# Experts' rows turned by VectorE from quarter gathers, instead of by TensorE from whole rows

### What is the reference?

```python
xn = _layernorm(x, axis=-1)
# attention, one head of 1024
Q = xn @ Wq.T + bq;  K = xn @ Wk.T + bk;  V = xn @ Wv.T + bv
attn = softmax(Q @ K.T * D ** -0.5)
# experts: each row goes through the one of 8 with the highest score
scores = einsum('bsh,eh->bse', x, gate_w)
onehot = one_hot(argmax(scores), 8)
expert_out = einsum('bsh,efh->bsef', x, expert_w)          # here x is xn
ffn = xn + einsum('bsef,bse->bsf', expert_out, onehot)
out = x + attn @ V + ffn
```

### What does the change do?

The gather of a tile's 128 rows of 1024 becomes four gathers of 128 quarter rows of 256. Quarter k takes, for 32 rows of the tile, the four quarters of each to the four groups of 32 partitions (index list perm4), so that a VectorE transpose by squares of 32x32 gives a quarter of xgT; the host lays the weights out in the matching order. Quarters go round seven places (xq). VectorE turns a tile at the start of the step in which TensorE did so before, ahead of its other work of the step, and writes xgT itself; TensorE's transposes and ScalarE's copy are gone. GpSimd issues quarter 4n + 7 + k in half step half(n) + k, once the place's tile has been turned, and the first seven in step 123. The routing is spread over 17 parts from step 102 instead of 12 from step 106, with the new list at its end, and the gate's units run slightly faster (7/6 a step instead of 9/8). MB goes from 9 to 8: block 8's row maximum and row sum are done by VectorE and no more by TensorE.

The diff, cut:

```diff
--- before.py
+++ after.py
@@ -22,13 +22,15 @@
 NP = 16 * NB
 FIN = NP - 4
 BD = 8
-MB = 9
+MB = 8
+SLOTS = 7
 LEAD = 20
 NX = 39
-R0 = 106
-C0 = R0 + 19
+R0 = 102
+C0 = 125
 SKIP = 65536.0
-ROUTE_AT = {R0 + s: k for k, s in enumerate((0, 3, 4, 5, 6, 7, 8, 9, 10, 11, 12, 15))}
+ROUTE_AT = {R0 + s: k for k, s in enumerate((0, 1, 4, 5, 7, 8, 9, 10, 11, 12, 13, 14,
+                                         15, 16, 17, 19, 20))}
 G0 = -2
 
 
@@ -39,7 +41,7 @@
 
 def units_before(c):
 
-    return min(4 * NT, min(8, (c + LEAD) // 2) + max(0, c - G0) * 9 // 8)
+    return min(4 * NT, min(8, (c + LEAD) // 2) + max(0, c - G0) * 7 // 6)
 
 
 EARLY = (14, 16, 18, 20, 22, 24, 26, 28, 30, 27, 29, 31)
@@ -156,7 +158,6 @@
     tri = at("tri_s", [128, 256], BF16, RT + 10368)
 
     We = at("We", [128, 8 * D], BF16, ZB)
-    xg = at("xg", [128, D], BF16, ZB + 16384)
     xgT = at("xgT", [128, D], BF16, ZB + 18432)
     ye = at("ye", [128, 2 * D], F32, ZB + 20480)
 
@@ -180,6 +181,10 @@
     ub = at("ub", [128, 8], BF16, SB + 2752)
     mx = at("mx", [128, 2], F32, SB + 2784)
     M4 = at("M4", [128, 8], F32, SB + 2784)
+    xq = [at(f"xq{k}", [128, 256], BF16, o) for k, o in enumerate(
+        [ZB + 16384 + 512 * k for k in range(4)] + [SB + 1280, SB + 3040, SB])]
+    perm4 = [at("perm4a", [128, 96], U32, SB + 3552),
+             at("perm4b", [128, 60], U32, SB + 512)]
     X4 = at("X4", [128, 32], F32, SB + 2912)
     cqL = at("cqL", [32, 128], F32, SB + 768)
     linv = at("linv", [128, 2], F32, SB + 2816)
@@ -518,12 +522,15 @@
                     bounds_check=w_rows, oob_is_err=False
                 ).then_inc(ld_w[h], 16)
 
-            def gather_x(n):
-                if n >= 1:
-                    g.wait_ge(t_xT, n)
+            xnb4 = s_xnb.rearrange("r (a f) -> (r a) f", a=4)
+
+            def gather_q(q):
+                if q >= SLOTS:
+                    g.wait_ge(v_xT, (q - SLOTS) // 4 + 1)
+                idx = perm4[0][:, q:q + 1] if q < 96 else perm4[1][:, q - 96:q - 95]
                 g.indirect_dma_start(
-                    xg[:], None, s_xnb, bass.IndirectOffsetOnAxis(perm[:, n:n + 1], 0)
-                ).then_inc(ld_xg, 16)
+                    xq[q % SLOTS][:], None, xnb4, bass.IndirectOffsetOnAxis(idx, 0)
+                ).then_inc(ld_xq[q % SLOTS], 16)
 
             def scatter_y(n):
                 g.wait_ge(a_y, 2 * n + 2)
@@ -540,8 +547,10 @@
             issued = 0
             for c in range(-LEAD, LAST + 1):
                 for h in (2 * c - 1, 2 * c):
-                    if h in T_AT and T_AT[h] + 1 < NX:
-                        gather_x(T_AT[h] + 1)
+                    for k in range(4):
+                        n = T_AT.get(h - k)
+                        if n is not None and SLOTS + 4 * n + k < 4 * NX:
+                            gather_q(SLOTS + 4 * n + k)
                     if h in H0_AT and H0_AT[h] + 1 < NX:
                         gather_w(H0_AT[h] + 1, 0)
                     if h in H1_AT and H1_AT[h] + 1 < NX:
@@ -556,16 +565,19 @@
                 n = 6 + (c - 1) // 4
                 if c % 4 == 1 and 6 <= n < 32:
                     cast_w(n)
-                if c == R0 + 16:
+                if c == R0 + 19:
                     g.wait_ge(v_perm, 1)
+                    g.wait_ge(t_inv, 1)
+                    g.wait_ge(cw, 16 * 32)
+                    gather_w(0, 0)
+                    gather_w(0, 1)
+                if c == R0 + 21:
                     for p in range(4):
                         g.wait_ge(st_xnb[p], 16 * 8)
                     g.wait_ge(ld_z, 32)
-                    gather_x(0)
                     g.wait_ge(v_perm, 2)
-                    g.wait_ge(cw, 16 * 32)
-                    gather_w(0, 0)
-                    gather_w(0, 1)
+                    for q in range(SLOTS):
+                        gather_q(q)
                     base_stored(NT - 1)
                 if c % 16 == 0 and 16 <= c < NP:
                     owed += [(c // 16 - 1, 0), (c // 16 - 1, 1)]
@@ -753,11 +765,11 @@
 
             def row_sums(b):
 
-                if b <= 8 or b == NB:
-                    v.wait_ge(t_l, min(b, 9))
+                if b < MB or b == NB:
+                    v.wait_ge(t_l, min(b, MB))
                     v.reciprocal(linv[:], pM[:, 0:2]).then_inc(v_l, 1)
                     return
-                v.wait_ge(v_accf, b - BD)
+                v.wait_ge(v_accf, b - BD) if b > BD else v.wait_ge(p_fold, BD)
                 across(acc[:, 0:256], Alu.add)
                 v.reciprocal(M4[0:32, :], M4[0:32, :])
                 v.drain()
@@ -811,69 +823,58 @@
...
-                if k in (7, 8, 9, 10):
-                    s = slice(8 * (k - 7), 8 * (k - 7) + 8)
+                if k in (10, 11, 12, 13):
+                    s = slice(8 * (k - 10), 8 * (k - 10) + 8)
                     v.tensor_tensor(A3[:, s, :], last(rr[:, s], 128), mid(I128, 8),
                                     op=Alu.is_equal).then_inc(v_inv, 1)
...
@@ -890,6 +891,41 @@
                     v.tensor_scalar(w3[:, :, 1], et, P2, 1.0, op0=Alu.add, op1=Alu.add)
                     v.drain()
                     v.sem_inc(v_perm, 1)
+                if k == 15:
+                    v.wait_ge(t_inv, 1)
+                    v.tensor_copy(t39[:, 0:78], pE[:, 0:78])
+                    v.drain()
+                    v.tensor_scalar(dm, hi, 0.0, SP1, op0=Alu.is_equal, op1=Alu.mult)
+                    v.scalar_tensor_tensor(lo, hi, 128.0, lo, op0=Alu.mult, op1=Alu.add)
+                    v.drain()
+                    v.scalar_tensor_tensor(lo, lo, -128.0, dm, op0=Alu.add, op1=Alu.add)
+                    v.drain()
+                    v.tensor_copy(perm[:], lo)
+                if k == 16:
+                    p4 = cpr[:, 0:156].rearrange("p (n g) -> p n g", g=4)
+                    for g in range(4):
+                        for q in range(4):
+                            v.tensor_copy(p4[32 * q:32 * q + 32, :, g],
+                                          lo[32 * g:32 * g + 32, :])
+                    v.drain()
+                    for half4, cols in zip(perm4, (slice(0, 96), slice(96, 156))):
+                        v.tensor_scalar(half4[:], cpr[:, cols], 4.0, A128, op0=Alu.mult,
+                                        op1=Alu.add)
+                    v.drain()
+                    v.sem_inc(v_perm, 1)
+
+            xT4 = xgT[:].rearrange("p (c g t) -> p g c t", c=8, g=4)
+
+            def turn_x(n):
+
+                if n >= 1:
+                    v.wait_ge(t_H, 2 * n)
+                for k in range(4):
+                    q = 4 * n + k
+                    v.wait_ge(ld_xq[q % SLOTS], 16 * (q // SLOTS + 1))
+                    op = v.transpose(xT4[:, k],
+                                     xq[q % SLOTS][:].rearrange("p (c i) -> p c i", c=8))
+                op.then_inc(v_xT, 1)
 
             def psum(G):
 
@@ -897,7 +933,7 @@
                 o = 1024 * ((2 * G) % LEAD)
                 P0, P1 = ringP[:, o:o + 512], ringP[:, o + 1024:o + 1536]
                 if G % 8 == 0:
-                    v.wait_ge(t_l if G <= 64 else v_l, G // 8)
+                    v.wait_ge(v_l, G // 8)
                     v.tensor_tensor(acc[:], P0, P1, op=Alu.add).then_inc(v_sum, 1)
                 else:
                     v.drain()
@@ -910,6 +946,9 @@
                                     op=Alu.add).then_inc(v_accf, 1)
 
             for c in range(-LEAD, LAST + 1):
+                for h in (2 * c, 2 * c + 1):
+                    if h in T_AT:
+                        turn_x(T_AT[h])
                 if c % 16 == 14 and 0 <= c < NP:
                     row_sums(c // 16 + 1)
                 first = c in SUB_AT and SUB_AT[c] % 8 == 0
@@ -1064,12 +1103,6 @@
                                         (gq % 2) * 4096 + (h + 1) * 2048]
                                     ).then_inc(st_Q[gq % 2], 16)
 
-            def evict_x(n):
-                a.wait_ge(t_xT, n + 1)
-                if n >= 1:
-                    a.wait_ge(t_H, 2 * n)
-                a.copy(xgT[:], pEb[:]).then_inc(a_xT, 1)
-
             def evict_y(n, h):
                 a.wait_ge(t_H, 2 * n + h + 1)
                 if n >= 2 and h == 0:
@@ -1313,17 +1344,14 @@
                                               start=False, stop=(c == NP - 1 and kt == 1))
                 lm.then_inc(t_l, 1)
 
-            def turn_xg(n):
-                t.wait_ge(ld_xg, 16 * (n + 1))
-                t.wait_ge(a_y, 2 * n) if n else t.wait_ge(v_perm, 1)
-                for dc in range(8):
-                    tr = t.transpose(pEb[:, dc * 128:(dc + 1) * 128],
-                                     xg[:, dc * 128:(dc + 1) * 128], identb[:])
-                tr.then_inc(t_xT, 1)
-
             def expert(n, h):
                 t.wait_ge(ld_w[h], 16 * (n + 1))
-                t.wait_ge(a_xT, n + 1) if h == 0 else t.wait_ge(a_y, 2 * n + 1)
+                if h == 0:
+                    t.wait_ge(v_xT, n + 1)
```

(52 more changed lines are left out.)

### What did one profiled run look like?

How to read it: one execution, slowest core, us unless ns; L and a number is a source line. 1 busy time by engine, 2 the same in 40 slices (tenths; PEclk the granted TensorE clock), 3 DMA queues, 4 the chain that set the end, 5 groups by cost and what they waited for, 6 DMA issues and landing times.

```text
span 1356.8 us, 24530 instructions; the slowest of 8 cores (1352.3 to 1356.9 us)
## 1 busy us (share of the span) xinstructions
PE 1322.0 (97%) x8612; PEld 819.1 (60%) x8750; DVE 879.6 (65%) x1378; ACT 572.7 (42%) x767; POOL 437.2 (32%) x395
## 2 busy tenths in 40 slices
PE   6999999999999999999999999999999999999997
PEld 2455444467666666666666666666666666666653
DVE  3798688767787887878878643645454444545363
ACT  4666243434443444444443243434343343434342
POOL 1011000002543545435452424333432433333431
PEclk9999999999999999999999999999999999999999
DMA  9998668852487767677562244474646465663546
GB/s 213 282 258 182 165 194 222 250 186 79 109 158 169 136 138 169 122 183 127 140 142 36 74 75 100 98 146 80 138 73 139 79 141 86 124 133 63 79 66 129
DMA packets 59051, 185.99 MB, mean 137 GB/s; under 512 B 15569, under 2 KB 15953, under 8 KB 56338
## 3 DMA queue, kind: packets, MB, share of 16 engines
q0 software_dynamic: 28768, 86.29, 39.0%
q1 hardware_dynamic: 25984, 83.40, 18.8%
q10 hardware_dynamic: 4178, 14.72, 3.1%
HBM read 202.70 MB, written 87.29 MB: 214 GB/s over the span
## 4 chain that ended last, share of the span: by engine, by line
PE 91%; DMA 3%; DVE 2%; issue 1%; ACT 1%; DVEq 1%; ACTq 0%; POOL 0%; SPq 0%; POOLq 0%
PE pS L1260 30%; PE pO L1277 30%; PE pE L1328 9%; PE pO L1241 5%; PE pO L1159 4%; PE pS L1241 3%; PE pS L1159 2%; PE pO L1217 2%; PE pO L1260 1%; PE pE L1320 1%; DMA Wv<-wvT 1%; DMA xin<-x 1%; DMA fin<-out 1%; PE pS L1217 1%; PE pE L1150 1%
## 5 line engine op out<-in xcount | busy, mean ns | idle before, releaser
L1277 PE MATMUL pO<-V,ring 128*128 128x512 bf16 x1917 | 462.0, 379 | 8.3 <-ACT stag L1096 2.5
L1260 PE MATMUL pS<-Qb,xnT 128*128 128x256 bf16 x3840 | 458.3, 273 | 0.2 <-DVE run L701 0.2
L1260 PEld LDWEIGHTS pS<-Qb,xnT 128*128 128x128 bf16 x3840 | 374.9, 98 | 90.5 <-issue 0.4
L701 DVE TENSOR_TENSOR run<-run,pS 128x512 f32<-128x512 f32 x225 | 154.7, 688 | 321.8 <-ACT ring L1115 314.3
L1115 ACT COPY ring<-pS 128x512 f32<-128x512 f32 x240 | 140.4, 585 | 461.7 <-PE pS L1260 430.6
L1277 PEld LDWEIGHTS pO<-V,ring 128*128 128x128 bf16 x2016 | 195.6, 98 | 198.9 <-issue 6.5
L623 DVE SCALAR_TENSOR_TENSOR dump<-px,nmean,G 128x1024 uint8<-128x1024 f32 x192 | 252.6, 1316 | 26.0 <-DMA px<-x 6.4
L775 DVE TENSOR_TENSOR ring<-ring,pM 128x1024 f32<-128x1024 f32 x128 | 155.3, 1215 | 2.5 <-issue 2.4
L515 POOL DMA_INDIRECT We<-s_W,widx x78 | 86.2, 1105 | 214.4 <-PE pE L1328 144.3
L1127 ACT ACTIVATE ring<-ring,cst_s 128x1024 bf16<-128x1024 f32 x128 | 147.5, 1153 | 2.7 <-DVE ring L775 2.7
L1328 PE MATMUL pE<-We,xgT 128*128 128x512 bf16 x604 | 143.1, 379 | 1.1
(11 more groups left out here) (159 smaller groups left out, 1001.5 us busy)
## 6 DMA issues: line engine op xcount, KB each, us to landing
px<-x SPq DMA_DIRECT2D x64, 512.0 KB, 5.6
xin<-x SPq DMA_DIRECT2D x32, 512.0 KB, 6.5
s_W<-ewp POOLq DMA_DIRECT2D x32, 512.0 KB, 8.8
out<-px SPq DMA_DIRECT2D x32, 512.0 KB, 6.8
out<-stag POOLq DMA_DIRECT2D x30, 512.0 KB, 7.1
s_xnb<-xnb SPq DMA_DIRECT2D x32, 256.0 KB, 5.5
s_Q<-Qst ACTq DMA_DIRECT2D x14, 512.0 KB, 7.3
Qb<-s_Q ACTq DMA_DIRECT2D x14, 512.0 KB, 4.0
```

The lines of the kernel that those rows point to most:

```text
L701: v.tensor_tensor(rn, rn, ps, op=Alu.max).then_inc(v_max, 1)
L1260: mm = t.matmul(out, xnT4[:, 2 * k + kt, dc, :], rows[:, dc, :], start=(dc == 0), stop=(dc == 7))
L1277: mm = t.matmul(pO[q][:, h * 512:(h + 1) * 512], ptile(c, kt, q), V3[:, 2 * k + kt, h * 512:(h + 1) * 512], start=(k + kt == 0), stop=(k = ...
```

### What were the times without the change?

| what | before |
|---|---|
| time, median of 3 | 1359.16 us |
| time of the profiled execution | 1358.46 us |
| its span, slowest core (all cores 1352.3 to 1356.9) | 1356.9 us |
| TensorE matmuls busy | 1322.0 us (97%) |
| VectorE busy | 879.6 us (65%) |
| ScalarE busy | 572.7 us (42%) |
| GpSimd busy | 437.2 us (32%) |
| granted clock of TensorE, all cores | 0.998 to 1.0 |
| chain of waits: share of TensorE | 91% |
| row gathers xg: issue to landing, median | 5.2 us |
| first and last transpose of xg on TensorE | 779.4 and 1325.5 us |
| 790 to 1330 us: busy share of the 16 DMA engines by q0 (GpSimd's queue) | 48.9% |

### Did it help?

The edit cost 3.2% of the run time.

The changed kernel took 1414.36 us (median of 4 executions, 1392.77 to 1424.19) against 1358.68 us before. From the two undisturbed executions (1413.29 and 1392.77 us) the ratio is 1.0324, 95% interval 1.0193 to 1.0454. It is slower, and not evenly so.

The account below looks back on a forecast made before the run. The prediction took TensorE's own gapless list of work to bound the kernel from about 790 to 1330 us. Its sum was 1359.2 - 17.6 (transposes) - 1 (block 8) + 1.5 (first-tile stall) = 1342 us, range 1338 to 1352.

Parts of the forecast that it names:

- TensorE's list bounds the stage: From about 790 to 1330 us TensorE has no gap, so work leaving its list comes off the span.
- eight transposes of a tile: TensorE's transposes of an expert tile delay the next matmuls by 0.45 us, not their modelled 0.61 us; they leave.
- 17.6 us for 39 tiles: Experts' stage: forecast gain from taking the transposes of all tiles off TensorE's list.
- 1 us for block 8: Estimated gain from moving block 8's row maximum and row sum from TensorE to VectorE.
- 1.5 us of stall at the first tile: Allowed loss at the first tile, where seven issues follow the late routing closely.
- VectorE has room for the transposes: Experts' stage: four quarter transposes add at most 1.84 us a tile, about 13 us more on 45 per 100 us.
- GpSimd has room for three more issues a tile: Experts' stage: issues at 1.04 us each add 122 us in all; GpSimd's share goes from 0.38 to some 0.6.
- The rival that was named: Late quarter gathers delay VectorE's row maxima and stall TensorE 1 us a tile: 1380 us; chance of slower 0.09.

### Why was the prediction wrong?

The forecast was 1342 us, 1338 to 1352, with 0.85 for faster; measured were 1414.36 us. Point by point:

- TensorE's list bounds the stage, and eight transposes of a tile cost it 0.45 us: right. After the change the scores follow the product with V after 1.73 us with nothing between, and the fastest core ended at 1340.2 us.
- 17.6 us for 39 tiles, plus 1 us for block 8, less 1.5 us of stall at the first tile: right in kind, with the stalls too small. With whole rows gathered once a tile and VectorE turning, the kernel gained 12 us (1346.4 against 1358.1 us). There TensorE still waited 2.1 and 0.6 us for VectorE's running maximum at the first tile, and 3.2 us for turns, 2.6 of them late in the stage: with 0.4 us for an eviction 6.3 us in all, against the 1.5 us allowed. Behind such a late wait the clock was granted at its lower level too (0.83 as the mean of 1290 to 1300 us on core 3 of the changed kernel). With TensorE's turn put back and the rest of the change kept the kernel took 1360.2 us against 1360.58 us, so the gain is the turn's, and block 8, the routing and the gate work together brought nothing measurable.
- VectorE has room for the transposes: right. Four took 1.42 us, below the 1.84 us allowed, and VectorE was busy 58.2 us of 100 on a core without stops.
- GpSimd has room for three more issues a tile: **this is the step that failed.** Its share went from 0.38 to 0.59, as the forecast worked out (some 0.6), and an issue took 0.97 to 1.0 us. But the forecast priced an issue by GpSimd's own time only. The main cause of the slowdown is what the 156 quarter gathers, with up to seven allowed under way, do to the rest of the core: on the cores of one die all engines stop together again and again, TensorE for up to 1.95 us at a time, with nothing to wait for in the profile. On the slowest core that was 22.4 us of TensorE's time directly, beside 18.1 us of waiting for VectorE's turn and 5.9 us for ScalarE's eviction, which were 3.2 and 0.3 us on a core without stops. All of TensorE's waits came to 53.1 us there and to 6.5 us on the core that ended 71.5 us earlier. The lower clock (a mean of 0.983 against 0.999) accounts for at most 22 us more, an estimate from the two means.
- That the gathers bring the stops, and that it isn't GpSimd's busy time or their number alone, six measurements show. With 39 gathers and otherwise the same work the kernel took 1346 us, with 78 gathers 1349.8 us, neither with such a stop on any core. With 156 gathers of only 32 rows each, so no more rows than the 39, it took 1414.6 and 1418.2 us, with up to 18.8 us of stops on a core. With the 156 quarter gathers kept but at most two under way, seven cores had 0.8 us of them or less, and the eighth 4.0 us, 3.75 of these in one wait where other cores wait for VectorE. With TensorE turning and 117 spare gathers beside its 39, at most two spare ones under way, no core had more than 1.2 us, though GpSimd issued as much as in the changed kernel. And with the 156 quarter gathers kept but three of four transposes left out, one core still had 23.4 us of stops, so most of VectorE's turning isn't needed for them. Whether 156 gathers are needed, or fewer with more than three under way would do, no run shows.
- The rival that was named, 1 us of stall a tile because VectorE waits for quarters that GpSimd issues late, and 1380 us, had the right side and the wrong cause. On the slowest core VectorE's turns waited 7.2 us for TensorE, 4.5 us for a release from outside the profiled instructions, which may be a landing, and 2.2 us for nothing that shows; on a core without stops they waited 1.3 us for landings. It became real in other kernels: with four gathers of 32 rows a tile VectorE's turns waited 42.3 us for landings on a core without stops, and TensorE 9.8 us for the turns. With at most two quarter gathers under way GpSimd was late, and TensorE waited 23.1 us for weights.
- A rule that might have raised the doubt holds for another mechanism: the Trainium skill, "SBUF — State Buffer", "SBUF: two separate sides", tells that some VectorE operations lock GpSimd out of the port by which it writes the descriptors of its DMAs. Here the trace doesn't show it: a quarter's issue took 0.97 us in the median (0.99 to 1.00 in the mean) beside VectorE's transposes, an issue before the change 1.03 us in the mean, and the held-up engines include TensorE.

What the stop is made of stays open: the profile shows no waiting, the DMA engines are busy only 5% in it, and cores of one die have it in the same places while the other die has none. So is why one die has them, as both run the same program. The recording of the trace may have a part in it, which no run here tests: the trace of the changed kernel holds 6205 to 6742 landings a core on the die with stops and 9049 to 9066 on the other, and it is alike in every other profiled run with stops. Missing landings by themselves don't go with stops, as the kernel before has 6942 to 7248 on all cores and no such stops.

### What carries over to other kernels?

The busy share of GpSimd is no budget for more DMA issues: in this kernel the same bytes in 39 or 78 gathers were 0.7 to 0.9% faster than before and in 156 gathers 1.2 to 4% slower. Where work can be moved off the engine that bounds the stage without more of GpSimd's DMAs, move it so, and where more are needed, watch how many may be under way; here VectorE's turn was worth its 12 us, and a layout that needed four gathers a tile gave back more. And compare the cores before reading the page of the slowest: equal work with spans of 1340 and 1412 us says at once that the order of the work alone can't be the cause. The same comparison tells a real "issue" wait from one whose releaser the profile missed on one core.

### What did the runs show of the hardware that was not expected?

- All engines of a core can stop together with nothing to wait for: in 785 to 790 us of core 7, TensorE was busy 1.78 us, VectorE 1.56, ScalarE 0.68, GpSimd 0.00, the DMA engines 5%.
- The stops keep to one die: 0 us on cores 0 to 3 and 3.6 to 22.4 us on cores 4 to 7 in one execution, 1.8 to 10.6 us on cores 0 to 3 and 0 us on cores 4 to 7 in one of a later series.
- They don't follow GpSimd's load: 58.4 us of 100 busy, with at most three row gathers under way, went without them, and core 7 of the changed kernel, with up to seven allowed, had them at 53.7 us. Nor do they follow the bytes: none at 39 and at 78 gathers, up to 18.8 us on a core at 156 gathers of 32 rows.
- An issue costs GpSimd nearly the same whatever it fetches: 0.99 us for 128 quarter rows, 0.90 us for 32 whole rows, 1.04 us for 128 whole rows.
